# Weight transposes outside a five-bank ring, and the inverse's column steps divided 9, 4 and 18

### Which function is being tuned?

```python
qkv = einsum('bth,ch->btc', x, W_qkv)          # 8192 channels, then a causal 4-tap convolution and silu
z   = einsum('bth,vh->btv', x, W_z)
for each token t:                               # state per head: 128 x 128
    state = state * d_t
    delta = (v_t - k_t @ state) * b_t
    state = state + outer(k_t, delta)
    o_t   = q_t @ state
y   = o * silu(z);  y = y * rsqrt(mean(y * y) + 1e-6) * norm_w
out = y @ W_out.T
...
def weight_quant(w):                            # for the feed-forward part
    scale = clip(mean(abs(w)), 1e-5)
    return clip(round(w / scale), -1, 1)
```

### Which lines change?

The weights' transposes (`wq`) get bank 0, and the other 35 results take the five banks in turn without counting them. By this the last output chunk, `("out", 3)`, moves from bank 0 to bank 4 and `wq` from bank 4 to bank 0; the rest stay. GpSimd's 31 column steps, before 7, 7 and 17 between the chunks of y, become 9, 4 and 18.

```diff
-BANK = [u % 5 for u in range(len(BODY))]
+BANK = [0 if k == "wq" else sum(r != "wq" for r, _, _ in BODY[:u]) % 5 for u, (k, _, _) in enumerate(BODY)]
...
                 normalised(it, par, 1)
                 if not last:
-                    for j in range(7):
+                    for j in range(9):
                         eliminate(nxt, j)
                 normalised(it, par, 2)
                 if not last:
-                    for j in range(7, 14):
+                    for j in range(9, 13):
                         eliminate(nxt, j)
                 normalised(it, par, 3)
                 if not last:
-                    for j in range(14, BLK - 1):
+                    for j in range(13, BLK - 1):
                         eliminate(nxt, j)
```

### What did one profiled run look like?

How to read it: one execution, slowest core, us unless ns; L and a number is a source line. 1 busy time by engine, 2 the same in 40 slices (tenths; PEclk the granted TensorE clock), 3 DMA queues, 4 the chain that set the end, 5 groups by cost and what they waited for, 6 DMA issues and landing times. The chain is left out here.

```text
span 3742.0 us, 63674 instructions
## 1 busy us (share of the span) xinstructions
PE 3438.5 (92%) x19816; PEld 2041.7 (55%) x19846; DVE 2207.1 (59%) x3984; ACT 1741.1 (47%) x4467; POOL 1726.4 (46%) x3100
## 2 busy tenths in 40 slices
PE   5899999999999999999999999999999999677776
PEld 4455555555555555555555555555555555333333
DVE  3555555655555555555555555555555555388887
ACT  2444444444444444444444444444444443355554
POOL 0445555555555554545444445454544454233332
PEclk9999999999999999999999999999999999788887
DMA  3111111112111111112111111121111110400000
GB/s 129 74 51 52 51 52 51 52 41 76 52 48 51 52 51 52 51 59 69 37 48 49 51 51 52 62 74 51 52 51 52 51 51 17 145 23 8 8 8 15
DMA packets 112328, 193.49 MB, mean 52 GB/s; under 512 B 54384, under 2 KB 54512, under 8 KB 101872
## 3 DMA queue, kind: packets, MB, share of 16 engines
q1 hardware_dynamic: 111984, 189.21, 14.9%
HBM read 172.39 MB, written 16.79 MB: 51 GB/s over the span
## 5 line engine op out<-in xcount | busy, mean ns | idle before, releaser
L502 PE MATMUL A<-xt,wqkv_sb 128*128 128x512 f32 x2048 | 986.7, 625 | 11.0 <-DMA cw<-in_convw 9.0
L1014 DVE SCALAR_TENSOR_TENSOR cv<-A,cw,cv 128x511 f32<-128x511 f32 (+2 forms) x768 | 574.0, 747 | 445.6 <-ACT cv L790 427.4
L502 PEld LDWEIGHTS A<-xt,wqkv_sb 128*128 128x128 f32 x2048 | 401.4, 201 | 439.9 <-issue 431.7
L1252 POOL TENSOR_TENSOR gle<-con,cur 128x512 f32<-128x512 f32 x128 | 142.8, 1136 | 1048.6 <-PE A L513 1048.6
L553 PE MATMUL A<-wz_sb,xt 128*128 128x512 f32 x1024 | 460.5, 598 | 33.2 <-DVE b_xacc L1114 25.4
L577 PE MATMUL A<-wout_sb,yT 128*128 128x512 f32 x1024 | 463.7, 595 | 11.1 <-ACT yT L858 11.1
L1279 POOL TENSOR_TENSOR Xs<-Xs,Xd 128x126 f32<-128x126 f32 (+22 forms) x992 | 380.5, 384 | 77.7
L1276 POOL TENSOR_TENSOR Xd<-As,Xs 128x126 f32<-128x126 f32 (+22 forms) x992 | 368.4, 371 | 78.9 <-DVE As L1070 8.2
L804 ACT ACTIVATE th<-cv 128x512 f32<-128x512 f32 x256 | 161.3, 630 | 430.6 <-DVE cv L1014 430.6
L790 ACT ACTIVATE cv<-A,cw 128x512 f32<-128x512 f32 x256 | 175.3, 685 | 363.8 <-PE A L502 349.1
L553 PEld LDWEIGHTS A<-wz_sb,xt 128*128 128x128 f32 x1024 | 190.2, 191 | 275.1 <-issue 247.7
(11 more groups left out here) (183 smaller groups left out, 6368.1 us busy)
## 6 DMA issues: line engine op xcount, KB each, us to landing
wqkv_sb<-in_wqkv SPq DMA_DIRECT2D x64, 1024.0 KB, 6.5
wz_sb<-in_wz SPq DMA_DIRECT2D x32, 1024.0 KB, 7.1
wout_sb<-in_wout SPq DMA_DIRECT2D x32, 1024.0 KB, 6.0
wn<-in_wffn SPq DMA_DIRECT2D x32, 320.0 KB, 3.1
a_x<-in_x SPq DMA_DIRECT2D x4, 1024.0 KB, 5.2
xT_scratch<-xts SPq DMA_DIRECT2D x4, 1024.0 KB, 3.9
xt<-xT_scratch SPq DMA_DIRECT2D x4, 1024.0 KB, 5.0
b_xacc<-in_x SPq DMA_DIRECT2D x4, 1024.0 KB, 5.3
```

Of the source, the lines that this page charges most:

```text
L502: last = pe.matmul(slot(kind, m)[:, :], wqkv_sb[:, k, n * P:(n + 1) * P], xt[:, k, :], start=(k == 0), stop=(k == HC - 1))
L1014: ins = dve.scalar_tensor_tensor(o, slot(kind, m)[:, 0:T - j], cw[:, par, n, TAPS - 1 - j:TAPS - j], o, ALU.mult, ALU.add)
L1252: pool.tensor_tensor(gle[:, c % 2, :, :], le, per_head(cur[:, par, GLOG, c, :]), ALU.mult)\
```

### How fast was the old version?

| | |
|---|---|
| median of 3 runs | 3741.66 us (3735.55 to 3745.87) |
| profiled execution, its own time | 3743.84 us |
| its span | 3742.0 us |
| TensorE (PE) busy | 3438.5 us, 92% |
| VectorE (DVE) busy | 2207.1 us, 59% |
| GpSimd (POOL) busy | 1726.4 us, 46% |
| ScalarE (ACT) busy | 1741.1 us, 47% |
| mean granted TensorE clock | 0.947 |

### What did the forecast say?

TensorE was taken as the bound in the 32 passes of the first part. Waits of 25.4 + 27.8 = 53 us off 3741.7 gave 3688.5, set at 3690 us for a little back in other waits; range 3674 to 3708.

### Did it help?

Faster: a run takes 1.4% less time than it did.

The kernel took 3685.82 us (median of 4 runs, 3684.69 to 3690.11), against 3739.55 us before (4 runs, 3735.55 to 3745.87). The ratio is 0.9857, 95% interval 0.984 to 0.9874: 53.7 us less between the medians.

What follows compares the result with a forecast made beforehand.

Steps and rivals of the forecast that it cites:

- The bank: Pass end, TensorE before the next z chunk: the wait for VectorE's addition of the last output chunk goes, 25.4 us.
- The column steps: Pass end, TensorE before the last transposes of y: the wait for GpSimd's normalised y goes, 27.8 us.
- The fit: GpSimd before normalising chunk 2: column steps 7 and 8, 1.87 us, fit into 2.17 us of idle time.
- GpSimd's inverse: GpSimd at pass end: its inverse ends earlier, about as much as TensorE does, so the next pass finds it ready.
- The way to a slower end: TensorE's granted clock, 0.97 to 0.98, falls two hundredths: some 65 us over the passes, about 3754 us; slower, chance 0.03.

### Why the prediction came out

**The main cause.** Two waits of TensorE at the end of a pass were taken away. TensorE is the bound in the 32 passes of the first part (busy 2906.7 of 3001.1 us before), and it had paid each wait in 31 of them: 25.4 us for VectorE's addition of the last output chunk, because the next pass's first gate projection (the z chunk) lay in the same bank, and 27.8 us for GpSimd's normalised last chunk of y, because GpSimd did seven column steps first. TensorE's idle time in the passes fell by 51.2 us, the passes by 55.4, the kernel by 53.7. With the banks alone changed the kernel took 39.6 us less and the second wait stayed; with the steps alone 24.4 us less and the first stayed. The forecast was 3690 us; 3685.8 was measured.

**The bank.** Said: the z chunk would wait only for ScalarE's early copy of the weights' transposes, so all 25.4 us would go. The wait for VectorE went entirely. Moving only the last output chunk, to bank 3, with the weights' transposes left where they were, gave the same within the intervals (33.7 us less). So it is the neighbours in one bank that cost, and nothing about the weights. The size of the term missed two things, and they worked against each other. First, 6.4 us came back in 13 passes as issue time with no releaser in the profile, all at the turn of the loop: at the 14 pass ends where it turns, the way from the start of the last output chunk's matmuls to the z chunk was 4.56 us before and 4.16 on average after, so only 0.40 us went there. Second, the wait shown is less than the time it costs: at the 17 other pass ends the way was 4.48 us with a wait of 0.78, and 3.54 with none, so 0.94 us went. Together that is about 22 us for the 25.4 said.

**The column steps.** Said: GpSimd's column steps 7 and 8 take 1.87 us and fit into 2.17 us of GpSimd's idle time, and the last chunk's normalisation then moves up by twice the 0.9 us that TensorE waits. The wait went, and the normalised chunk was there 1.7 us ahead of need. From the start of the 16 output matmuls to the transposes behind them it was 7.93 us before and 6.87 after: 1.06 us in each of 31 passes, about 33 us for the 27.8 said. The fit was mis-sized: the two steps took 2.54 us. Step 7 now ran beside two VectorE instructions with two SBUF inputs each, and its two halves took 0.81 and 0.71 us where they had taken 0.35 and 0.39; with step 13 alone moved, and step 7 left where it was, GpSimd was busy for 1731.3 us, as with the banks alone (1731.7), against 1755.0 with the whole change. The Trainium skill, "SBUF — State Buffer", section "Who interferes with whom", says that such a VectorE instruction contends with a GpSimd instruction that reads SBUF, and the trace agrees. It cost TensorE nothing that the profile notes, since chunk 2 had room. Nor was that idle time needed: with step 13 alone moved behind the last chunk TensorE's idle time ahead of these transposes was 0.5 us in all and the ratio 0.9874, against 0.9857, though with no margin left. GpSimd's inverse was in time, as said: no wait of TensorE after the change names a column step.

**The clock.** The way to a slower end was a fall in the granted clock from 0.97 by two hundredths. A smaller fall did happen: the passes spent 188 us at half clock, 164 before, and 208 with the steps alone, whose mean granted clock was 0.940 to 0.942 against 0.946 to 0.949 before. At half clock a microsecond does about half a microsecond's work (a projection matmul is noted with 592 ns in the median, and with up to 1222), so 24 us more are worth up to 12 us, less where TensorE stood idle in them. The loss came with the column steps and not with the banks: with step 13 alone put behind the last chunk, the banks as in the whole change, the time at half clock was 188 us, and 143 with the banks alone. Whether the step's new place does it or the wait that went stays open. In this way the 44 us more at half clock with the steps alone took part of their gain: they gave 24 us although the wait of 27.8 us went and with it 9.8 of the 20.9 us that TensorE had stood idle, in 15 passes, ahead of the small matmuls that merge the inverse's blocks. Of the 39.6 us that the banks alone gave, about 22 are the z chunk's way, 7.2 idle time ahead of these merges, and up to 10 the 20 us less at half clock.

**The sum.** The forecast of 53 us and the 53.7 us measured agree more closely than the terms, and that is luck: the two terms measured about 22 and 33 us for 25.4 and 27.8 said, the idle time ahead of the merges fell by 4.2 us that the forecast did not count, and the clock took up to 12. These do not add up exactly to the 55.4 us of the passes, and what is left over stays open. Nor do the two parts add up: alone they gave 39.6 and 24.4 us, some 10 more than together. The idle times of the profiles show where: that ahead of the merges fell from 20.9 to 13.7 us with the banks alone and to 11.1 with the steps alone, but only to 16.7 with both; what sets it, the profile does not show.

### What carries over to other kernels?

Where results go through a ring of banks by their number modulo the ring, look at the seam of the loop: 36 results in 5 banks put the last and the next first into one bank, and TensorE waited for an addition there in every pass. When a helper engine works between deadlines, order its work by which deadline the bound engine waits for, and ask for more lead than the wait shown: with one step moved behind the last chunk instead of three steps placed anew, the wait was gone with no lead to spare. Price a wait on TensorE from start to start of its matmuls, not by the idle time alone, and at the same place of the loop before and after. Two waits that go singly may share a third: the gains of the banks and of the steps alone added up to 64.0 us, and the whole change gave 53.7.

### What did the runs show of the hardware?

- The idle time that the profile notes before a matmul is shorter than the delay: 0.90 noted, 1.06 from start to start; 0.78 noted, 0.94; none noted, 0.18. The rows' busy time contains the rest: the 16 output matmuls are noted with 7.03 us and followed by the next after 6.87.
- The granted clock had two levels, 1.00 and 0.50, mixed in windows that hold both: in 27 of the 32 passes of the kernel before TensorE fell to the lower (1.2 GHz), 164 us in all, each time behind a stretch of small matmuls, in 15 of them with a stop of 0.9 to 2.4 us and in 12 with none noted. A block of 8 matmuls behind it took 6.30 us with the stop and 5.37 without, instead of 3.60. The Trainium skill, "TensorE: Matmul & The Clock Gate", section "What's actually happening", names these two levels, 1.2 and 2.4 GHz; the trace agrees.
- The two halves of a GpSimd column step of 96 elements took 0.81 and 0.71 us beside VectorE instructions with two SBUF inputs, 0.35 and 0.39 us without; GpSimd's busy time rose from 1726.4 to 1755.0 us for the same work, and only to 1731.7 with the banks alone.
- TensorE's mean granted clock was 0.948 to 0.951 in four executions with the banks alone, and 0.940 to 0.945 in four with GpSimd's step 13 put behind the last chunk besides, which also took the wait for y away.
